# A decoder layer on one core: column sums and corrections inside K's loop, two of four output tiles seeded in PSUM, one V tile moved

## What was changed

Five pieces move. The column sums' matmuls and the operations on `corr_f` go into the last two of K's eight loop rounds, which are written out for that. The first slot's maximum is taken before Q's norms are waited for, and one chunk's low part comes behind it. The last V tile, of which 9 of 12 matmuls stood in the slot before, stands whole in the next slot, and the base weights' second half is loaded into another buffer one step earlier. The coefficients of the rows' quantisation take two linked operations in place of three, with a negated mean made ahead, and the orders of the rows' statistics and quantisation change. Row tiles 1 and 2 get their residual written into the PSUM tile ahead of the base projection, which adds onto it; their last addition is made by ACT rather than DVE.

```diff
@@ sync: loads of the last pair, stores
-                        sp.wait_ge(w_lo_pool, 4 * p + j - 1 + peeled(p, NP - 1, NP) * (j // 2))
-                    if j % 2:
+                        sp.wait_ge(w_lo_pool, 4 * p + j - 1)
+                    if peeled(p, NP - 1, NP) and j == 2:
+                        load_wv(p + 2, 1, 1)
+                    elif j % 2:
                         load_wo(2 * p + j // 2)
...
-                sp.wait_ge(out_done, n + 1)
+                if seeded(t):
+                    sp.wait_ge(out_done_act, n)
+                else:
+                    sp.wait_ge(out_done, max(1, n - 1))
                 sp.dma_start(out[t][:, cols], xn[:, t, cols]).then_inc(stored, 16)
@@ tensor
+            if seeded(t):                       # seeded(t): t in (1, 2)
+                pe.wait_ge(x_res_made, x_res_count(t))
...
-                    pe.matmul(dst, xnt_hi[:, c, tt], hi, start=(c == 0), stop=False, skip_group_check=True)
+                    pe.matmul(dst, xnt_hi[:, c, tt], hi, start=(c == 0 and not seeded(t)), stop=False,
+                              skip_group_check=True)
...
-            with pe.Fori(1, NH // 4) as i:
+            with pe.Fori(1, NH // 4 - 2) as i:
                 for r in range(4):
                     project(i, r, 0)
...
                 pe.matmul(p_flat[b], ones_r[:], ctx_sum[:, b, :], start=True, stop=True).then_inc(col_sums_ready, 1)
+            for i in range(NH // 4 - 2, NH // 4):
+                for r in range(4):
+                    project(i, r, 0)
...
-                    elif peeled(s, NS - 5, NS - 4):
-                        v_tile(p + 1, j, 1 - par, w_lo_pool, 4 * p - 1, range(0, NC - 1))
-                    else:
+                    elif not peeled(s, NS - 5, NS - 4):
                         v_tile(p + 1, j, 1 - par, w_lo_pool, 4 * p - 1)
...
-                v_tile(NP - 1, 3, 1, w_lo_pool, 0, range(NC - 1, NC))
+                v_tile(NP - 1, 3, 1, w_lo_pool, 0)
@@ scalar
+            act.wait_ge(row_part_done, 1)
+            for n, (t, cols, y) in enumerate(out_parts()):
+                if seeded(t):
+                    act.wait_ge(y_ready, n + 1)
+                    act.activation(xn[:, t, cols], y, ACT.Identity, bias=rsd[:, t:t + 1]).then_inc(out_done_act, 1)
@@ vector: the steps beside K's units
-                    elif n < 18:
-                        sum_ctx((n - 12) // 3, n % 3)
-                    elif n == 18:
+                    elif n < 15:
+                        for k in range(2 * (n - 12), 2 * (n - 12) + 2):
+                            sum_ctx(k // 3, k % 3)
+                    elif n == 15:
                         bias_scaled = scale_bias()
-                    elif n < 23:
+                    elif n < 20:
                         done(bias_scaled)
-                        seed_acc(n - 19)
+                        seed_acc(n - 16)
+                    elif n < 24 and n % 2 == 0:
+                        high_made = corr_high((n - 20) // 2)
+                    elif n < 24:
+                        corr_low((n - 20) // 2, high_made)
...
             weights_lo(0, 0, NH)
-            make_corr(0)
-            make_corr(1)
@@ vector: the first slot
                 dve.tensor_reduce(nmax[:, n, :], p_s[:], AX.X, ALU.max, negate=True).then_inc(max_done, 1)
+                if peeled(s, 0, 1):
+                    dve.wait_ge(rms_done, 2)
...
             mean_squares(p_flat[2], 2)
+            slot_max(0, 0, 0)
             first_pairs_lo(3)
-            dve.wait_ge(rms_done, 2)
-            slot_max(0, 0, 0)
             slot_norm(0, 0)
@@ vector: the rows' stages
+            def minus_mean(t, count=1):
+                a = slice(t, t + count)
+                return later(dve.tensor_scalar(cm[:, a], mv[:, a, 0], -1.0, None, ALU.mult))
...
                 link(dve.tensor_scalar(cs[:, a], rstd[:, a], qc[:, 0:1], None, ALU.mult))
-                link(dve.scalar_tensor_tensor(out=cm[:, a], in0=mv[:, a, 0], scalar=-1.0, in1=cs[:, a],
-                                              op0=ALU.mult, op1=ALU.mult))
-                dve.tensor_scalar(cb[:, a], cm[:, a], qs_b[:, 1:2], None, ALU.add).then_inc(coef_ready, count)
+                for i in range(t, t + count):
+                    dve.tensor_scalar(cb[:, i:i + 1], cm[:, i:i + 1], cs[:, i:i + 1], qs_b[:, 1:2],
+                                      ALU.mult, ALU.add).then_inc(coef_ready, 1)
...
-                dve.scalar_tensor_tensor(out=x_res[:, t, :], in0=acc[t][:], scalar=qc[:, 2:3], in1=bb_b[:],
-                                         op0=ALU.mult, op1=ALU.add).then_inc(x_res_made, 1)
+                if seeded(t):
+                    dve.wait_ge(x3_lo_done, t + 1)
+                dve.scalar_tensor_tensor(out=tile_bank[t] if seeded(t) else x_res[:, t, :], in0=acc[t][:],
+                                         scalar=qc[:, 2:3], in1=bb_b[:], op0=ALU.mult, op1=ALU.add
+                                         ).then_inc(x_res_made, 1)
...
             pair_variance(n)
+            minus = minus_mean(0, 2)
             probs_lo(NS - 1)
             last_out_lo(2)
-            coefficients(1, 0, 2)
+            coefficients(1, 0, minus, 2)
             last_out_lo(3)
             quantise(0)
+            quantise(1)
             n2 = stats1(2)
-            quantise(1)
             variance(2, n2)
+            minus2 = minus_mean(2)
             n3 = stats1(3)
+            coefficients(2, 2, minus2)
             variance(3, n3)
-            coefficients(2, 2)
+            minus3 = minus_mean(3)
             n0 = stats3(0)
-            coefficients(3, 3)
             quantise(2)
+            coefficients(3, 3, minus3)
...
             keep_x2(1)
+            keep_x2(3)
+            x3_lo(2)
             keep_x2(2)
-            x3_lo(2)
-            keep_x2(3)
             x3_lo(3)
```

More of the change, by code:

```diff
@@ L291, in decoder_layer @@
         x_res_made = sem("x_res_made")
+        out_done_act = sem("out_done_act")
         x3_normed = sem("x3_normed")
@@ L318, in out_parts, with x_res_count, seeded @@
             return whole + [(NT - 1, slice(g * PW, (g + 1) * PW), half) for g, half in enumerate(last_halves())]
+        def x_res_count(t):
+            return (1, 2, 4, 3)[t]
+        def seeded(t):
+            return t in (1, 2)
         def peeled(n, first, end):
@@ L478, in transpose_x3 @@
             for c in range(NC):
-                mm = pe.transpose(tile_bank[t][:, c * P:(c + 1) * P], xn[:, t, c * P:(c + 1) * P], ident[:])
+                mm = pe.matmul(tile_bank[t][:, c * P:(c + 1) * P], xn[:, t, c * P:(c + 1) * P], ident[:],
+                               start=(c == 0), stop=(c == NC - 1), is_transpose=True, skip_group_check=True)
             mm.then_inc(x3t_ready, 1)
         def low_rank(pe, t):
-            pe.wait_ge(x_res_made, t + 1)
+            pe.wait_ge(x_res_made, x_res_count(t))
             pe.wait_ge(x3_lo_done, t + 1)
@@ L987, in last_pair @@
                 exps(s + 3, 1, 1)
-                pair_weights_hi(0, 1, 1, landed + 1)
+                pair_weights_hi(1, 1, 1, landed + 1)
                 probs_hi(s + 3)
@@ L1131, in last_pair @@
                 pair_chunk_lo(1, 0, 0, n + 1)
-                pair_chunk_lo(1, 1, 0, n + 2)
+                pair_chunk_lo(1, 1, 1, n + 2)
             pair(0, 0)
@@ L1288, in sum_ctx, with corr_high, corr_low @@
                                       ).then_inc(ctx_summed, 1)
-            def make_corr(b):
+            def corr_high(b):
                 dve.wait_ge(col_sums_ready, b + 1)
-                link(dve.tensor_scalar(corr_f[:, b, :], p_flat[b], qc[:, 10:11], None, ALU.mult))
+                return later(dve.tensor_scalar(corr_f[:, b, :], p_flat[b], qc[:, 10:11], None, ALU.mult))
+            def corr_low(b, n):
+                done(n)
                 low = slice(P // 2, P)
@@ L1478, in variance, with coefficients @@
                 dve.tensor_scalar(vare[:, t:t + 1], mv[:, t, 1:2], qc[:, 9:10], None, ALU.add).then_inc(var_ready, 1)
-            def coefficients(n, t, count=1):
+            def minus_mean(t, count=1):
+                a = slice(t, t + count)
+                return later(dve.tensor_scalar(cm[:, a], mv[:, a, 0], -1.0, None, ALU.mult))
+            def coefficients(n, t, minus, count=1):
                 a = slice(t, t + count)
                 dve.wait_ge(rstd_ready, n)
+                done(minus)
                 link(dve.tensor_scalar(cs[:, a], rstd[:, a], qc[:, 0:1], None, ALU.mult))
-                link(dve.scalar_tensor_tensor(out=cm[:, a], in0=mv[:, a, 0], scalar=-1.0, in1=cs[:, a],
-                                              op0=ALU.mult, op1=ALU.mult))
-                dve.tensor_scalar(cb[:, a], cm[:, a], qs_b[:, 1:2], None, ALU.add).then_inc(coef_ready, count)
+                for i in range(t, t + count):
+                    dve.tensor_scalar(cb[:, i:i + 1], cm[:, i:i + 1], cs[:, i:i + 1], qs_b[:, 1:2],
```

(5 more changed lines are left out.)

## The computation

```python
x = x + attn(layernorm(x))          # q = rms_norm(h @ Wq + bq, gq), k likewise, v = h @ Wv + bv
                                    # softmax(q k^T / sqrt(128)) v, per head; then @ Wo + bo
x = x + matmul(fake_quant(layernorm(x)), fake_quant(ctx))
                                    # fake_quant: q = clip(round(v / s + z), 0, 255); (q - z) * s
h = layernorm(x)
w = softmax(h @ router_W.T + router_b), summed per expert through expert_map
x = x + h @ base_W.T + base_b + 2 * ((h @ A.T) * w) @ B
```

## The kernel as it stood

| | before |
|---|---|
| median of 3 runs | 528.82 us (528.77 to 529.16) |
| profiled execution, its own time | 529.91 us |
| its span in the trace | 528.1 us |
| TensorE busy | 513.7 us (97%) |
| VectorE busy | 340.7 us (65%) |
| ScalarE busy | 355.1 us (67%) |
| GpSimd busy | 260.7 us (49%) |
| granted TensorE clock | 1.0 of full speed |

### Profiler output for the unedited kernel

How to read it: one execution, slowest core, us unless ns; L and a number is a source line. 1 busy time by engine, 2 the same in 40 slices (tenths; PEclk the granted TensorE clock), 3 DMA queues, 4 the chain that set the end, 5 groups by cost and what they waited for, 6 DMA issues and landing times.

```text
span 528.1 us, 9721 instructions
## 1 busy us (share of the span) xinstructions
PE 513.7 (97%) x3186; PEld 457.7 (87%) x3187; DVE 340.7 (65%) x718; ACT 355.1 (67%) x742; POOL 260.7 (49%) x221
## 2 busy tenths in 40 slices
PE   6999999999999999999999999999999999998896
PEld 6888888788888889999999999999999999997685
DVE  6354444476666677676666676666666677677884
ACT  4666666566666767777777777776777777866640
POOL 3444444365554446464654646556465564653320
PEclk9999999999999999999999999999999999999999
DMA  6444635333333221222112221112123412221002
GB/s 185 140 140 158 219 91 171 96 121 99 96 89 94 78 82 41 60 61 61 51 48 60 60 60 59 42 58 60 60 76 119 169 61 61 60 60 43 0 1 81
DMA packets 23783, 44.48 MB, mean 84 GB/s; under 512 B 3664, under 2 KB 3920, under 8 KB 23504
## 3 DMA queue, kind: packets, MB, share of 16 engines
q1 hardware_dynamic: 23760, 44.18, 28.1%
HBM read 41.55 MB, written 2.62 MB: 84 GB/s over the span
## 4 chain that ended last, share of the span: by engine, by line
PE 92%; DVE 4%; ACT 1%; DMA 1%; issue 0%; POOL 0%; SPq 0%; DVEq 0%
PE p_o L559 6%; PE p_v L639 6%; PE p_o L561 6%; PE p_v L641 5%; PE p_o L560 5%; PE p_v L640 5%; PE acc L653 5%; PE acc L654 5%; PE p_t L559 5%; PE p_t L561 5%; PE p_t L560 5%; PE p_t L625 5%; PE acc L655 5%; PE p_o L684 3%; PE p_s L616 3%; PE p_s L618 3%
## 5 line engine op out<-in xcount | busy, mean ns | idle before, releaser
L1092 POOL TENSOR_TENSOR wo_lo<-raw,wo_hi 128x512 fp32r<-128x512 f32 x31 | 40.5, 1306 | 100.5 <-ACT wo_hi L966 97.0
L1224 DVE TENSOR_TENSOR w_lo<-raw,w_hi 128x512 fp32r<-128x512 f32 x64 | 44.1, 690 | 70.2 <-ACT w_hi L811 70.0
L894 ACT ACTIVATE probs<-p_s,nbias,rq_t 128x256 f32<-128x256 f32 x128 | 71.2, 561 | 17.6 <-DVE nbias L1361 17.6
L811 ACT CAST w_hi<-raw 128x512 fp32r<-128x512 f32 x64 | 39.9, 623 | 62.3 <-PE p_o L561 31.0
L639 PE MATMUL p_v<-w_hi,xnt_hi 128*128 128x256 f32 x256 | 77.3, 302 | 0.1
L641 PE MATMUL p_v<-w_hi,xnt_lo 128*128 128x256 f32 x256 | 72.3, 282 | 0.0
L640 PE MATMUL p_v<-w_lo,xnt_hi 128*128 128x256 f32 x256 | 72.2, 282 | 0.0
L1074 POOL TENSOR_TENSOR acc_k<-acc_k,square 128x512 f32<-128x512 f32 x32 | 41.6, 1300 | 50.9 <-ACT square L826 50.9
L1074 POOL TENSOR_TENSOR acc_q<-acc_q,square 128x512 f32<-128x512 f32 x32 | 44.3, 1384 | 39.3 <-ACT square L826 39.0
L942 ACT CAST pt_hi<-p_t 128x512 fp32r<-128x512 f32 x64 | 37.4, 584 | 36.9 <-PE p_t L625 36.9
L1092 POOL TENSOR_TENSOR w_lo<-raw,w_hi 128x512 fp32r<-128x512 f32 x32 | 44.8, 1401 | 22.9 <-ACT w_hi L877 22.9
(11 more groups left out here) (310 smaller groups left out, 1473.4 us busy)
## 6 DMA issues: line engine op xcount, KB each, us to landing
raw<-in_wv SPq DMA_DIRECT2D x36, 256.0 KB, 2.6
raw<-in_wk SPq DMA_DIRECT2D x32, 256.0 KB, 2.6
raw<-in_wq SPq DMA_DIRECT2D x32, 256.0 KB, 2.6
raw<-in_wo SPq DMA_DIRECT2D x31, 256.0 KB, 2.6
ctx_f<-in_ctx SPq DMA_DIRECT2D x4, 512.0 KB, 3.8
xin<-in_x SPq DMA_DIRECT2D x4, 256.0 KB, 3.5
xb<-in_x SPq DMA_DIRECT2D x4, 256.0 KB, 5.7
ctx_kept<-ctx_k SPq DMA_DIRECT2D x1, 1024.0 KB, 5.2
```

The lines of the kernel that those rows point to most:

```text
L894: act.activation(probs[:, n, a, :], p_s[:, a, :], ACT.Exp, bias=nbias[:, n, a:a + 1], scale=rq_t[:, 2 * b + a:2 * b + a + 1], accum_out=rs ...
L1092: pool.tensor_tensor(dst, raw[:, slot, :], hi, ALU.subtract).then_inc(w_lo_pool, 1)
L1224: dve.tensor_tensor(w_lo[:, n, 0:NC * DH], raw[:, r, :], w_hi[:, n, 0:NC * DH], ALU.subtract).then_inc(w_lo_dve, 1)
```

## A guess before measuring

TensorE is busy 97% of the span, so gains come only where it waits and after its last matmul. 1.2 + 0.15 + 0.8 - 0.15 - 0.1 + 0.25, about 2.15 us, gave 526.6 us, 8 in 10 between 525.6 and 527.7.

## Timing with the edit

Run time went down by 0.67%.

The kernel after takes 525.43 us (median of 4 runs, 525.07 to 525.74), the kernel before in the same comparison 528.80 us (528.55 to 529.16). The ratio is 0.9933, with a 95% interval from 0.9917 to 0.9949, so the change gives 2.7 to 4.4 us. It is faster, as forecast, but by 3.37 us rather than 2.2 us, and the time lies just under the stated range (525.6 to 527.7 us).

The account below looks back on a forecast made before the run.

Parts of the forecast that it names:

- Corrections out of the gap between K and Q: Between K and Q: corrections moved beside K's last units, where VectorE is idle, cost nothing; about 1.2 us gained.
- The V tile in the softmax's wait: Last pair: nine matmuls of 0.12 us move into a wait of 1.43 us; about 0.8 us gained.
- The first softmax: First slot: softmax starts about 0.7 us earlier, but V's rounding, which VectorE's next work awaits, hardly does; 0.15 us gained.
- The negated mean ahead of the last low probabilities: Last pair: it stands between the variances and the last low probabilities, on which TensorE waits; about 0.15 us lost.
- the order of the coefficients: Rows' quantisation: the third tile's coefficients come earlier, the fourth's later; about 0.1 us lost.
- The operation on the variances: Last pair: read as taking 0.99 us, ahead of the negated mean and the last low probabilities.
- The way in which the prediction feared to end slower: Written-out rounds and new order bring four further short operations at 0.8 us each, ending at 529.7 us; slower: chance 0.03.
- The last additions: End of kernel: VectorE's last addition could start about 0.4 us earlier, but stores issue one by one; 0.25 us gained.

## Review

### Why the prediction was right in kind and wrong in size

The main cause of the measured 3.37 us is that three waits of TensorE, which is busy for 97% of the span, became shorter: by 1.28 us between K and Q, 0.67 us at the first softmax and 0.6 to 0.8 us in the last pair, as read from the starts of the same instructions before and after. (The attention runs in slots 0 to 63, and the last pair of heads is slots 60 to 63.) Each was found again alone: with only the corrections moved beside K's last units the kernel gained 1.2 us (interval 0.6 to 1.7), with only the first maximum taken earlier 0.7 us (0.1 to 1.3), with only the V tile moved 0.7 us (0.3 to 1.3).

- Corrections out of the gap between K and Q, forecast 1.2 us: right. The stretch shortened by 1.28 us, and nothing behind it gave that back.
- The V tile in the softmax's wait, forecast 0.8 us: right. With that part alone the stretch from the first product with V up to slot 62's scores took 278.46 us against 279.25, so 0.79 us. In the trace of the whole change it is 0.62 us, but at the V tile's place, from slot 60's scores to slot 61's, it is 0.78 us there too (4.33 to 3.55 us); the rest of the attention took 0.16 us more in that one execution, spread evenly. The kernel with the whole change and one more wait, on GpSimd, shows none of that (278.44 us against 279.25).
- The first softmax, forecast 0.15 us: this is the step that failed. The prediction followed the chain through the rounding of V to VectorE, and judged that it would hardly come earlier. The rounding did come 0.15 us earlier against the sums of Q's squares and VectorE's work behind it 0.3 us, but that chain was not the limit: VectorE's two-element operation behind the second maximum was held by GpSimd's subtraction for K's low part until that ended (199.23 and 199.21 us before, 197.08 and 197.05 after). GpSimd starts when ACT has rounded K, behind the second scores, and these came the full 0.67 us earlier. So the gain was 0.67 us, 0.52 us more than forecast. No run took this hold away at the first softmax; at slot 62 one did, as told below.
- The negated mean ahead of the last low probabilities, forecast 0.15 us lost, and the order of the coefficients, 0.1 us lost: too dark. This piece was not run alone. From slot 62's scores to slot 63's product with V, TensorE took 12.09 us, against 12.01 in the kernel with only the V tile moved, which has the same hold there (see the next point), and from there to the last projection 29.00 against 28.96: together 0.12 us lost, not 0.25. In detail, the third tile's transposition came 0.7 us earlier than the stretch around it (498.93 to 495.54 us, where the product with V before it moved from 491.21 to 488.54), TensorE then waited 0.5 us for the fourth tile, and that came at the old distance; the earlier third tile was worth nothing.
- The operation on the variances, read as 0.99 us, was taken for a cost of that operation. It was a wait for GpSimd's last subtraction for the base weights, and it was 0.23 us after the change. That gave nothing either, because slot 62's two-element operation was held in its place (1.27 us). The cost of the two doesn't add up: whichever is held delays TensorE by 0.8 us, and in seven of the eight kernels' traces the stretch from slot 62's scores to slot 63's product with V takes 11.8 to 12.1 us. With GpSimd's subtraction made to wait for slot 62's operation, neither was held (0.16 and 0.23 us), and the stretch took 11.30 us. So the base weights' earlier load, alone, measured 528.39 us against 528.43 us: nothing by itself. The way in which the prediction feared to end slower, more such long operations, did not happen: one was paid before and one after. (Four at 0.8 us each would have ended at 529.8 us, by its own terms, rather than its 529.7.) That this stretch came out near the forecast is luck, since the prediction knew of neither hold, and one took the other's place.
- The last additions, forecast 0.25 us: 0.27 us on VectorE (3.46 to 3.19 us behind the last projection's start); that part alone measured 0.1 us, with an interval from -0.4 to 0.6 us.

The Trainium skill, in "SBUF — State Buffer", section "Who interferes with whom", says that a VectorE instruction with two SBUF inputs and a GpSimd instruction that reads SBUF exclude each other, and that the later one waits for the whole of the earlier. The traces agree: in each of the eight traces 30 or 31 of the 64 operations on the maxima are held, and each of them starts 0.04 to 0.84 us behind a subtraction on GpSimd and ends within 0.03 us of its end. For an operation with one SBUF tensor, like that on the variances, the same page of the Trainium skill names VectorE's two-port modes; in which mode it ran, no trace here shows.

Added up in the stretches that the change touches, the traces give 1.28 + 0.67 + 0.62 - 0.10 - 0.04 + 0.27 = 2.7 us, and the parts timed one by one 2.85 us (the sum of their ratios' distances from 1, 0.0022, 0.0003, 0.0014, 0.0013 and 0.0002, times 528 us). That lies at the lower end of the measured 2.7 to 4.4 us; each part's own interval is about 0.5 us wide to either side, so their sum doesn't exclude 3.37 us. With the first softmax sized rightly, the forecast would have been about 526.1 us, within its range. The other 0.5 to 0.7 us of the median, which took the time out of the range, stay open. What the traces before and after show beyond these stretches lies where the change doesn't compute, at the two ends of the span: K's second unit starts 0.2 us earlier, and the span ends 2.7 us behind the last addition, not 4.0 us. (That is 1.5 us in this pair of traces, more than the medians leave open, as the traced execution of the kernel before, with 529.91 us, was slower than its median.) Both vary whatever the kernel: the former start lies between 12.8 and 14.2 us in the eight traces, and the end is 4.0, 4.0 and 3.8 us behind the last addition in three of the five traces in which VectorE makes all last additions, 2.5 us in the two others, and 2.7 us in all three in which ACT makes two of them. In the three long ones the last two stores, of 128 KB each, took 3.3 to 3.5 us from issue to landing (the median of the two), in the others 2.0 or 2.1 us. That would fit a gain by the new order of the stores, but that part alone showed none in its time.

### What to carry to other kernels

Where a two-element operation takes 0.5 us or 1 us among others of 0.16 us, compare its end with the ends of the other engines' long instructions before pricing it: it may be a wait, and what moves then is the other engine's end, not the operation. When TensorE is the bottleneck, follow the chain to its next start through every engine that VectorE can be held by, GpSimd included. And where two instructions race within 0.2 us, a part that removes one hold may only let the next one happen; order them by a wait, if both come early enough.

### What the runs showed of the hardware that was not expected

GpSimd's subtraction of a 128x512 tile (1.29 to 1.41 us) held VectorE's operations on 128x2 elements in SBUF until it ended: in place of 0.16 us they took 0.48 to 0.65 us in every second slot from 3 to 59 of every trace, 0.62 to 1.00 us in slot 1 and up to 1.27 us in slot 62. With GpSimd's subtraction made to wait in slot 62, the operation there fell from 1.27 to 0.16 us. An operation of VectorE with its input in PSUM ran beside it: in the kernel after, the row statistics from an accumulator at 485.46 us took 0.69 us, during a subtraction on GpSimd from 485.29 to 486.70 us, and the same operation, from 486.49 us on and so mostly behind that subtraction, 0.70 us.

Which of VectorE and GpSimd came first in slot 62 changed between traces in which both have the same work there: 0.16 us ahead for VectorE in the trace before, 0.11 and 0.08 us ahead for GpSimd with only the corrections or only the load changed. VectorE's operation started 1.75 us behind slot 62's scores in all eight traces; GpSimd's subtraction started 1.63 to 1.91 us behind them where nothing made it wait. GpSimd's start hangs on a transfer: in the trace before, the weights for it were issued at 477.67 us and ACT rounded them at 480.42 us, 2.75 us later; in the trace after that took 2.59 us (474.87 to 477.46 us).
